# Full attentions: the matmuls of two maxima issued together instead of one by one

## The edit

In the full attentions the loops over maxima take two at a time. The function `maximum` waits for the banks of both uses and then issues both matmuls, one on each set of rows. The causal attention keeps steps of one. `issued`, which says how many maxima are issued by a unit, is rounded down to an even number in the full ones.

```diff
@@ issued(it, n)
                 reach += cost[done % NM]
                 done += 1
+            if not causal:
+                done -= done % 2
             return min(G * NM + done, GROUPS * NM)
@@ block.tensor
-            TOGETHER = 1
+            TOGETHER = 1 if causal else 2
             for m in range(0, issued(0, 0), TOGETHER):
                 maximum(m, m, TOGETHER)
```

## The program it belongs to

```python
q = q.reshape(B, S, H, DK)          # B=4, S=1024, H=16, DK=8
scores = jnp.einsum('bqhd,bkhd->bhqk', q, k) / np.sqrt(DK)
attn = jax.nn.softmax(scores, axis=-1)
o = jnp.einsum('bhqk,bkhd->bqhd', attn, v).reshape(B, S, D)
x = x + o @ w_o + b_o
```

## Where the time went without the edit

| | us |
|---|---|
| time before, median of 3 runs (lowest, highest) | 9166.74 (9163.15, 9172.74) |
| the profiled execution: its own time | 9173.22 |
| its span in the profile | 9171.5 |
| stretch 1000 to 1100, in a full attention: TensorE busy | 89.52 |
| the same: VectorE busy | 89.14 |
| the same: ScalarE busy | 73.20 |

### Its profile

One profiled execution on the slowest core, in us unless ns is written; L12 is line 12 of the kernel. 1 busy time (PEld: TensorE's weight loads), 2 busy tenths in 40 slices (PEclk: granted clock), 3 DMA queues, 4 the chain that ended last, 5 costly groups with the idle time before them and its releaser, 6 DMA issues. The chain is left out here.

```text
span 9171.5 us, 112124 instructions
## 1 busy us (share of the span) xinstructions
PE 7695.1 (84%) x39828; PEld 3374.8 (37%) x39828; DVE 5763.3 (63%) x9354; ACT 4506.3 (49%) x5672; POOL 364.4 (4%) x565
## 2 busy tenths in 40 slices
PE   6666888998798889859886877878888799997999
PEld 4542222343322234336643333322233333442344
DVE  6756888444588854439954544589976667453455
ACT  6873777533277753443234333357763455433232
POOL 0000000000000000001100000000000111000000
PEclk7777999999799999969998998989999789898999
DMA  0001000110100011001111200210002100130023
GB/s 11 1 1 44 19 16 11 41 37 17 44 15 19 12 34 37 23 18 69 62 53 32 58 26 29 73 36 17 19 9 75 51 19 19 52 91 22 0 77 96
DMA packets 268721, 318.04 MB, mean 35 GB/s; under 512 B 114416, under 2 KB 149361, under 8 KB 266929
## 3 DMA queue, kind: packets, MB, share of 16 engines
q1 hardware_dynamic: 268208, 311.32, 11.5%
HBM read 279.97 MB, written 29.62 MB: 34 GB/s over the span
## 5 line engine op out<-in xcount | busy, mean ns | idle before, releaser
L1228 DVE TENSOR_REDUCE a_halves<-a_ring 128x1 f32<-128x512 f32 (+3 forms) x3840 | 2313.9, 658 | 390.9 <-PE a_ring L1067 280.2
L1212 ACT ACTIVATE a_prob<-a_s_ps 128x1024 f32<-128x1024 f32 (+3 forms) x1920 | 1811.1, 981 | 823.8 <-PE a_s_ps L1104 818.6
L1067 PE MATMUL a_ring<-a_ks,a_qs 51*128 51x512 bf16 (+3 forms) x3840 | 1069.7, 385 | 185.7 <-DVE a_halves L1228 159.6
L510 ACT ACTIVATE m_gated<-m_gate_ps,m_ba 128x512 f32<-128x512 f32 x896 | 615.8, 687 | 1195.0 <-PE m_gate_ps L443 1129.9
L463 PE MATMUL m_out_ps<-m_hid,m_wd 128*128 128x512 f32 x2048 | 1057.1, 601 | 45.0 <-DVE m_hid L651 44.2
L1120 PE MATMUL a_o_ps<-a_prob,v 128*9 128x512 f32 (+3 forms) x7680 | 979.0, 592 | 2.9 <-ACT a_prob L1212 1.4
L1104 PE MATMUL a_s_ps<-a_qs,a_ks 51*128 51x512 bf16 (+3 forms) x3840 | 742.4, 379 | 118.6 <-ACT a_qs L1190 56.9
L651 DVE TENSOR_TENSOR m_hid<-m_gated,m_wide 128x512 f32<-128x512 f32 x512 | 354.6, 693 | 504.3 <-PE m_out_ps L463 499.9
L638 DVE SCALAR_TENSOR_TENSOR m_hid<-m_up_ps,m_bb,m_gated 128x512 f32<-128x512 f32 x384 | 288.2, 751 | 489.9 <-PE m_up_ps L448 426.9
L463 PEld LDWEIGHTS m_out_ps<-m_hid,m_wd 128*128 128x128 f32 x2048 | 370.3, 190 | 525.6 <-issue 380.2
L1104 PEld LDWEIGHTS a_s_ps<-a_qs,a_ks 51*128 51x128 bf16 x3840 | 185.2, 93 | 997.4 <-ACT a_prob L1212 622.3
(11 more groups left out here) (470 smaller groups left out, 9955.1 us busy)
## 6 DMA issues: line engine op xcount, KB each, us to landing
m_wide<-m_in_dram SPq DMA_DIRECT2D x768, 128.0 KB, 3.0
m_wide<-m_in_dram SPq DMA_DIRECT2D x256, 256.0 KB, 3.3
s_cn<-c_rows SPq DMA_DIRECT2D x64, 512.0 KB, 3.6
heads<-i_part SPq DMA_DIRECT2D x192, 128.0 KB, 1.7
a_qs<-heads SPq DMA_DIRECT2D x768, 32.0 KB
a_ks<-heads SPq DMA_DIRECT2D x768, 32.0 KB
m_wa<-in_L_ffn_W SPq DMA_DIRECT2D x2, 2048.0 KB
m_wd<-in_L_ffn_W SPq DMA_DIRECT2D x2, 2048.0 KB
```

The costliest lines, as they stand in the source:

```text
L510: nc.scalar.activation(gated[0:part, u % (2 if glu else HELD), :], gate_ps[0:part, u % 2, :], ACT.Silu if glu else ACT.Relu, bias=bias).th ...
L1067: mm = nc.tensor.matmul(ring[:, (use + i) % 3, 0:keys], qs[rows, g, pair, q * 128:(q + 1) * 128], ks[rows, g, pair, kh * TB:kh * TB + keys ...
L1212: nc.scalar.activation(prob[:, step % 4, 2 * pair:2 * pair + 2, off:TB], s_ps[:, use % 2, :, off:TB], ACT.Exp, scale=SCALE).then_inc(s.s_r ...
L1228: V.reduce_max(halves[:, q // 4, j * 4 + q % 4, kh:kh + 1], ring[:, use % 3, 0:keys], AX.X).then_inc(s.ring_read, 1)
```

## Expected

The prediction took a loop of four maxima, 2.69 us with 2.48 us of VectorE reductions, to set the full attentions' pace. Adding 0.01 us in each of 768 loops, 8 us, it forecast 9174 us, range 9152 to 9210.

## Timing with the edit

New time over old: 1.0063, so slower.

The changed kernel takes 9223.7 us, the median of 4 runs (9218.43 to 9229.7), against 9165.15 us for the kernel before in the same comparison (9163.15 to 9172.74, 4 runs). The ratio is 1.0063, with a 95% interval of 1.0045 to 1.0080: slower, by 58.5 us at the medians (clear of noise, though less than 1%), and outside the range of the prediction. The profiled execution took 9229.7 us, with a span of 9228.0.

The account below looks back on a forecast made before the run.

Parts of the forecast that it names:

- no change the likeliest: For the whole kernel, the prediction gave the same time a chance of 0.63, faster 0.12 and slower 0.25.
- 0.01 us more on the loop for the second matmul's issue: In the full attentions' loop of four maxima, the second matmul's issue adds 0.01 us, 8 us over 768 loops.
- was held until then anyway: In the loop, TensorE already waited until 1322.42 us for the fourth maximum, so the values should start at 1322.74 as before.
- the 0.08 that the prediction worked out: In the loop, the third maximum reaches VectorE at 1322.83 us, its reduction is due at 1322.91: 0.08 us left.
- The rounding of the counts: In the full attentions, rounding the issued maxima to even changes nothing, since a unit has exactly two.
- The slower way that was named: In the loops, a missed margin starves VectorE: 0.05 us each in 768 loops, 38 us, so 9205 us; slower had chance 0.25.

## Afterwards

### Why the prediction was wrong

The forecast was 9174 us (9152 to 9210), no change the likeliest; the changed kernel took 9223.7 us, 0.63% more than the kernel before.

A "maximum" is one matmul of TensorE into a bank and VectorE's reduction of that bank. In the bulk of a full attention the work repeats in a loop of four maxima, with the scores and the matmuls of the values between them; ahead of the first scores 48 maxima form an opening of their own. The change issues two maxima together, once the banks of both are free.

After such a wait TensorE starts the weight load 0.115 us after the reduction that frees the bank, instead of 0.053 us, and the matmul 0.03 us after the load instead of 0.004. This stands in the loop that sets the pace of the full attentions, which went from 2.685 to 2.778 us. All loops of the three attentions together grew by 56.7 us, and the attentions with their openings by 73.2 us. With only the two waits swapped, so that the blocking one sits on the matmul, the loop was 2.69 us again; the loops got back 53.9 of their 56.7 us, and the attentions 58 of their 73.2. The whole kernel was then still 26 us slower than before by the medians (ratio 1.0029, 1.0017 to 1.0042): 15 us of that stand in the attentions, 12 of them in the openings, and for the rest no cause is shown. With no pairing at all, but the same wait put on an instruction of its own, the kernel was slower by 0.47% (interval 0.32% to 0.63%), and its loops by 40.4 us.

**The step that failed: "0.01 us more on the loop for the second matmul's issue".** This was the only term of the sum on the loop, 8 us in all. The second matmul costs less than that: with the waits swapped an undisturbed loop is 0.004 us longer. What was missing is the wait in front of the pair: 0.062 us to the load and 0.026 us to the matmul, 0.09 us in a loop. For the 732 loops (the prediction took 768, since it counted the openings as loops) that would be 66 us; they grew by 56.7 us, so not every loop has it in full. The prediction said that TensorE "was held until then anyway", so that the matmuls of the values behind the pair would start as before. That was true of the bank and not of the instruction that waits for it: they started 0.09 us later.

**The openings were left out of the sum.** The prediction argued from one loop at full clock. The 48 maxima of each opening run at half the clock (granted 0.50), with no scores or values between them. There pairs can't keep up: two maxima took 1.45 us in the changed kernel and 1.39 us with the waits swapped, against 1.20 us for two singles. The three openings took 100.6 us before; they grew by 16.4 us in the changed kernel and by 12.4 us with the waits swapped. With the waits swapped and the openings as singles they were back to 100.6 us, and the kernel at a ratio of 1.0006 to the kernel before (0.9994 to 1.0017).

**What held.** In the loops the pairing itself changes next to nothing: the third maximum needn't go early, and with the waits swapped the undisturbed loop is 2.687 us against 2.683 (medians). The third maximum had a margin too, but of 0.05 us and not of the 0.08 that the prediction worked out. It set the reductions 0.62 us apart, a quarter of 2.48, and let the first end after that time; the records have them 0.60 to 0.61 us apart, each lasting 0.68 to 0.69. With the waits swapped the third maximum reached VectorE after 1.16 us, and its reduction started 1.205 us after the first, as in the kernel before. In the changed kernel the later start used the margin up, and that reduction began after 1.247 us. That delays nothing further: from the values to the next four reductions it is 1.62 us in both. The rounding of the counts changed nothing, since they were even.

**The slower way that was named** had VectorE starved for 0.05 us a loop because the third maximum comes late, and 9205 us. The third maximum did come 0.04 us late, but the loop grew by twice that for another reason: TensorE came late to the values and to everything behind them, and VectorE then waited 0.24 us at the end of the loop instead of 0.20. That this rival lay nearer to the measured time than the forecast did is luck.

### What to carry to other kernels

When an instruction gets a second wait, look in the built program at which of the two it keeps. Put the wait that blocks on the instruction itself (here that meant writing it first), and the one that is met early on the separate instruction; where one count implies the other, drop the implied one. Before matmuls are held back to go as a pair, add up the round trip, from the start of the reduction that frees the bank to the data of the next pair, at the clock of each stretch: it must be shorter than the reader takes for the pair, and a stretch at half the clock can fail where the rest holds.

### What the runs showed of the hardware

- A wait on an instruction of its own costs time even when everything behind it is ready: 0.115 us instead of 0.053 from the end of the reduction to the weight load (medians in each of the three full attentions), and 0.030 us instead of 0.004 from load to matmul. When such a wait is met early it costs little: with 3396 of them and the blocking wait elsewhere the loop was 2.687 us, against 2.683 with 1911.
- Two matmuls of 51 rows on the two halves of TensorE's rows start 0.003 us apart and reach VectorE as one does, 0.41 us after the first starts at full clock. The Trainium skill, "TensorE: Matmul & The Clock Gate", section "Measured speedup vs the span model", puts the issue of each further tile at about 4 ns; the traces agree, with 3 ns for the second.
- From a matmul's start to the start of the reduction it was 0.64 us at a granted clock of 0.50 (0.61 to 0.62 us behind a wait on an instruction of its own) and 0.41 us at 1.00.
